# Norm, routing, residual and turns at other steps of the two expert mixtures

### What does this kernel compute?

```python
x = x + attention(layernorm(x))
x = x + ffn(layernorm(x))
x = x + state_space(layernorm(x))
x = x + ffn(layernorm(x))

def ffn(x):                                  # E = 16 experts, I = 64, D = 128
    router_logits = sigmoid(x @ gate_w + gate_b)
    expert_values, expert_indices = top_k(router_logits, k=2)
    expert_values = expert_values / sum(expert_values, axis=-1, keepdims=True)
    hg = einsum('bsd,edi->bsei', x, experts_wg)
    hu = einsum('bsd,edi->bsei', x, experts_wu)
    all_outputs = einsum('bsei,eid->bsed', silu(hg) * hu, experts_wd)
    selected = take_along_axis(all_outputs, expert_indices[..., None], axis=2)
    expert_weighted = sum(expert_values[..., None] * selected, axis=2)
    return x + mlp(x, shared_wg, shared_wu, shared_wd) + expert_weighted
```

### Which lines change?

Only the tables of steps and the function that reads them change; every engine issues the same instructions. In numbers of the running steps, for the groups whose pieces lie between steps: route2 of groups 1, 2, 3 goes from steps 2, 11, 20 to 1, 10, 19, and route3 from 3, 12, 21 to 2, 11, 20. The norm of groups 2 and 3 goes from 2 and 11 to 4 and 13, the residual from 3 and 12 to 5 and 14, the turn from 4 and 13 to 6 and 15, and the split (high, low) from 5 and 14 to 6 and 15. The next layer's norm, in mixture one, goes from 13, 22, 31 to 14, 23, 32, its turn from 15, 24, 33 to 17, 25, 34, and its split from 16, 25, 34 to 17, 25, 34. Group 0 and the norm of group 1 keep their places.

```diff
-PREPARE = dict(statistics=-21, root=-17, norm=-16, residual=-15, turn=-14, high=-13,
-               low=-13, logits=-10, sigmoid=-9, natural=-8, route1=-8, route2=-7, route3=-6, turn_w=-5, w_high=-5)
-
-FINISH = dict(add_up=0, statistics=2, root=4, norm=4, turn=6, high=7, low=7)
+PREPARE = dict(statistics=-21, root=-17, norm=-14, residual=-13, turn=-12, high=-12,
+               low=-12, logits=-10, sigmoid=-9, natural=-8, route1=-8, route2=-8, route3=-7, turn_w=-5, w_high=-5)
+
+FINISH = dict(add_up=0, statistics=2, root=4, norm=5, turn=7, high=7, low=7)
+
+FINISH_FIRST = dict(turn=8, high=8, low=8)
...
-SECOND = dict(norm=-5.8, turn=-4.5)
+OWN = {0: dict(norm=-16, residual=-15, turn=-14, high=-13, low=-13, route2=-7, route3=-6),
+       1: dict(norm=-5.8, residual=-6, turn=-4.5, high=-4, low=-4)}
...
                 if piece == "root" and n == 1:
                     at = PREPARE["sigmoid"]
-                if piece in SECOND and n == 1:
-                    at = SECOND[piece]
+                at = OWN.get(n, {}).get(piece, at)
                 found.append((at, piece, n, "prepare"))
             if piece in FINISH and (with_finish and n + 1 < GROUPS or piece == "add_up"):
-                found.append((FINISH[piece] + STEPS * (n + 1), piece, n, "finish"))
+                at = FINISH_FIRST.get(piece, FINISH[piece]) if n == 0 else FINISH[piece]
+                found.append((at + STEPS * (n + 1), piece, n, "finish"))
```

### What does the profiler show before the change?

One profiled execution on the slowest core, in us unless ns is written; L12 is line 12 of the kernel. 1 busy time (PEld: TensorE's weight loads), 2 busy tenths in 40 slices (PEclk: granted clock), 3 DMA queues, 4 the chain that ended last, 5 costly groups with the idle time before them and its releaser, 6 DMA issues. The chain is left out here.

```text
span 808.5 us, 14388 instructions
## 1 busy us (share of the span) xinstructions
PE 741.7 (92%) x5520; PEld 502.7 (62%) x5520; DVE 450.9 (56%) x1216; ACT 386.0 (48%) x476; POOL 423.7 (52%) x311
## 2 busy tenths in 40 slices
PE   2789999999999999999999998988799998678998
PEld 1456555655655655565565554977688864567887
DVE  5765665575675566566566611544654547555342
ACT  2346545555555655555555452353563444355421
POOL 3346765685675667648657664033535422254343
PEclk9799999999999999999999999999999999899999
DMA  2000000000000000000000001622223000033232
GB/s 65 8 1 1 8 2 1 8 1 1 9 1 1 8 1 1 9 1 2 1 1 12 17 2 39 155 84 84 71 84 105 1 1 0 24 101 102 75 99 79
DMA packets 29752, 25.56 MB, mean 32 GB/s; under 512 B 10162, under 2 KB 21236, under 8 KB 29684
## 3 DMA queue, kind: packets, MB, share of 16 engines
q1 hardware_dynamic: 29684, 24.64, 10.4%
HBM read 23.32 MB, written 1.31 MB: 30 GB/s over the span
## 5 line engine op out<-in xcount | busy, mean ns | idle before, releaser
L378 POOL TENSOR_TENSOR all_x<-all_x,at_probs 128x1024 f32<-128x1024 f32 (+3 forms) x128 | 216.4, 1691 | 35.7 <-ACT at_probs L453 21.1
L453 ACT ACTIVATE at_probs<-at_ring 128x1024 f32<-128x1024 f32 x144 | 147.2, 1023 | 114.1 <-PE at_ring L625 107.3
L498 DVE CUSTOM_DVE_ANT_0 at_ring<-at_ring,at_after_query 128x128 f32<-128x128 f32 (+3 forms) x256 | 119.5, 520 | 74.2 <-PE at_ring L590 74.2
L643 PE MATMUL at_out<-at_probs,at_k_nat 128*64 128x512 f32 (+3 forms) x768 | 140.3, 494 | 1.1 <-DVE a_attn_t L521 0.9
L1086 POOL TENSOR_TENSOR m_prod<-m_gate,m_wb 128x512 f32<-128x512 f32 x64 | 81.9, 1285 | 109.1 <-ACT m_gate L941 104.1
L378 POOL TENSOR_TENSOR all_x<-at_probs 128x768 f32<-128x768 f32 (+1 forms) x32 | 67.0, 2095 | 130.9 <-ACT at_probs L453 130.7
L995 DVE TENSOR_TENSOR m_hid<-m_prod,m_u 128x512 f32<-128x512 f32 x64 | 44.0, 687 | 88.5 <-POOL m_prod L1086 82.1
L643 PEld LDWEIGHTS at_out<-at_probs,at_k_nat 128*64 128x64 f32 x768 | 49.2, 136 | 69.9 <-issue 66.0
L494 DVE TENSOR_REDUCE at_half_max<-at_ring 128x2 f32<-128x1024 f32 x64 | 75.4, 1221 | 12.4 <-PE at_ring L590 12.4
L941 ACT ACTIVATE m_gate<-m_g 128x512 f32<-128x512 f32 x72 | 42.6, 598 | 79.3 <-PE m_g L853 78.8
L861 PEld LDWEIGHTS m_acc<-rest_wd,m_hid 128*128 128x128 f32 x576 | 76.5, 195 | 6.2
(11 more groups left out here) (234 smaller groups left out, 1282.8 us busy)
## 6 DMA issues: line engine op xcount, KB each, us to landing
m_wb<-m_wt_far SPq DMA_DIRECT2D x128, 128.0 KB, 2.9
all_x<-in_L_attn_a_x SPq DMA_DIRECT2D x8, 256.0 KB, 3.7
at_w_raw<-in_L_attn_a_W_qk SPq DMA_DIRECT2D x8, 128.0 KB, 2.6
out<-all_x SPq DMA_DIRECT2D x4, 256.0 KB, 3.3
a_room<-in_L_attn_a_W_out SPq DMA_DIRECT2D x1, 512.0 KB, 4.0
m_raw_wg<-in_L_ffn_experts_wg SPq DMA_DIRECT2D x1, 512.0 KB, 4.6
m_raw_wu<-in_L_ffn_experts_wu SPq DMA_DIRECT2D x1, 512.0 KB, 4.2
rest_wd<-in_L_ffn_experts_wd SPq DMA_DIRECT2D x1, 512.0 KB, 4.2
```

Source lines behind the costliest of these rows:

```text
L378: return pool.tensor_tensor(sums[:, :, a * P:b * P], left, right, ALU.add)
L453: act.activation(probs[:, :, slot * BANK:(slot + 1) * BANK], pair("S", unit, slot)[:, :, :], ACT.Exp, scale=BETA).then_inc(exp_done, 1)
L498: last = dve.tensor_tensor_reduce(out=sums_ps, in0=sums_ps, in1=after_query[:, BANK - w:BANK], scale=1.0, scalar=MASKED, op0=ALU.add, op1= ...
L643: last = pe.matmul(out_ps[rows(l), o:o + (b - a) * P], k_nat[g % 3][:, j, rows(l)], probs[:, l, at:at + (b - a) * P], start=(j == 0), stop ...
```

### How fast was the old version?

| | before |
|---|---|
| median of 3 runs | 809.27 us (809.16 to 810.39) |
| profiled execution | 810.24 us, span 808.5 us |
| PE (TensorE matmul) busy | 741.7 us (92%) |
| DVE (VectorE) busy | 450.9 us (56%) |
| POOL (GpSimd) busy | 423.7 us (52%) |
| ACT (ScalarE) busy | 386.0 us (48%) |
| L861 PE, down projections | 76.8 us, x576 |
| L1086 POOL, product with the routing weights | 81.9 us, x64 |
| L995 DVE, hidden tile | 44.0 us, x72 |

### Did it help?

Faster: a run takes 1.5% less time than it did.

The change takes the kernel from 809.21 to 796.71 us, medians of 4 runs each (796.36 to 797.62 after); the ratio is 0.9847, with a 95% interval of 0.9834 to 0.9861. The profiled execution took 797.62 us, with a span of 795.8 us (808.5 before).

The account below looks back on a forecast made before the run. TensorE was taken to bound the kernel, stopped mainly by the turn of the routing weights. Gains of 10.7, 1.5 and 3 us made 15, less 3 for new waits: 809.3 - 15 + 3 = 797 us, range 793.5 to 801.5.

Parts of the forecast that it names:

- both waits: TensorE's waits for the next group's normalized rows (1.54 us) and the routing weights (2.45 us more): neither should be left.
- Six of the seven waits at the turn of the weights: TensorE's turn of routing weights: of 12.5 us, six waits, 10.7 us, go; 1.74 us ahead of mixture two stays.
- The wait for the norm: TensorE's wait for the next group's normalized rows: its removal adds 1.5 us to the gain.
- The slow matmuls behind the gaps: TensorE matmuls after three or four of the gaps: about 1 us each, 3 us gained, estimated from 0.63 against 0.40 us.
- The new waits: Waits of TensorE newly made by the moved pieces: 3 us set against the gain.
- 0.5 us at the turn of the weights: Mixture one: statistics plus last routing piece may end about 0.5 us after TensorE wants them, the product being late already.
- roots, residual and norms that no longer lay inside a stall: Second norm's root, residual and norms, no longer inside a stall: each can hold a product back by some tenths.
- Turn, split and low part in one step: These pieces sharing a step cost little, since ScalarE's next gate waits for TensorE anyway.
- The other side: Roots, residual and same-step turn and split delay gate, product and hidden tile at every group: 812 us; slower given 0.02.

Follow-up runs that it names:

- routing half alone: Kernel before with only route2 and route3 of groups 1 to 3 one step earlier, norm, residual, turns and splits unmoved: 799.65 us, ratio 0.9893.
- norm half alone: Changed kernel with route2 and route3 back at the earlier kernel's steps, so only norm, residual, turn and split are moved: 801.15 us, ratio 0.9913.
- taps elsewhere: Changed kernel with GpSimd's scaling of the state-space taps moved from group 3's residual (step 14) to group 2's (step 5): 796.26 us, ratio 0.9848.

### Why was the prediction nearly right, and where it was not?

**The main cause.** TensorE, the busiest engine (92% of the span), asked for each group's routing weights before VectorE had them: 12.5 us of waits at the turn of the weights, in seven waits, of which the change leaves 1.9 us in two. With that turn put one step later for groups 1 to 3 and VectorE's order untouched, the kernel took 798.54 us against 809.03 us beside it: 10.5 us (interval 8.5 to 12.6), where the whole change gives 12.5. So the cause is that the request came ahead of the weights. That VectorE has the norm and the routing in one step matters chiefly because it makes the weights late; by itself it costs less, as the waits of that kernel show: 3.0 us more for hidden tiles, and the norm's wait of 1.5 us.

The profiled executions can be summed. For each mixture: from the first gate matmul of step 0 to the next stage's first projection or the end of the span, the waits that TensorE's timeline lists in it, and the rest (worked out; for the filled kernel the 24 and 19 further matmuls, 0.23 us from start to start, are taken off as well).

| kernel | mixture one: length, waits, rest | mixture two: length, waits, rest |
|---|---|---|
| before | 102.0, 8.9, 93.1 | 100.1, 7.0, 93.1 |
| changed | 94.9, 4.5, 90.4 | 94.2, 2.8, 91.4 |
| routing half alone | 96.9, 6.3, 90.6 | 95.3, 3.8, 91.5 |
| norm half alone | 97.2, 6.9, 90.3 | 96.5, 4.9, 91.6 |
| before, gaps filled | 100.1, 4.1, 90.5 | 98.6, 2.7, 91.5 |
| before, weights turned one step later for groups 1 to 3 | 96.9, 5.0, 91.9 | 94.8, 3.1, 91.7 |

So of the 13.0 us that the two mixtures lost in these executions, 8.6 are waits and 4.4 are matmuls at full clock instead of a lower one. The rest is nearly the same in every kernel whose clock was 1.00 through both mixtures, which is why the halves (the routing's move alone 8.8 us, the norm's alone 7.3 us) add up to more than the whole: both recover the clock, and their savings in waits, 5.8 and 4.1 us, overlap by 1.3 us. With the weights turned later, 7.8 us are waits and 2.6 us clock; its mixture one kept a stretch of lower clock (0.88 and 0.70 from 572 to 580 us), which makes its rest 91.9.

**What TensorE waited for, and that both waits would go.** Right, but for a small rest. Six of the seven waits at the turn of the weights were expected to go, 10.7 us; the total fell by 10.6 us, the one ahead of mixture two stayed (1.73 us), and 0.19 us was left at group 2, where 0.5 us had been allowed for. The wait for the norm, 1.5 us, went.

**The slow matmuls behind the gaps.** The mechanism was right and the term was mis-sized: 3 us were expected, from matmuls of 0.63 against 0.40 us, and the profiled executions show 4.4 us. Before, the granted clock was 0.58 to 0.84 in the stretches behind the waits of 2.19, 1.54 and 2.45, and 2.18 us, which is 1.2 GHz part of the time and 2.4 GHz for the rest, and the changed kernel had 1.00 in both mixtures. With useless matmuls in the gaps of the kernel before, the clock was 1.00 in the same stretches and the kernel took 807.46 us in place of 809.03. The Trainium skill says, in "TensorE: Matmul & The Clock Gate", section "What's actually happening", that the granted clock has two levels and follows how busy the engine has been; the filled kernel, busier in the gaps and at 1.00, agrees, and in windows of 1 us the kernel before shows 1.00 up to 550 us and 0.50 from 551 to 554 us.

In timed runs that filling was worth 1.6 us (interval 0.7 to 3.0), while the two mixtures of its profiled execution were 3.4 us shorter than before: 4.2 us of faster matmuls, less the 0.8 us that the filling cost. The lower clock itself was no chance of one execution, for every timed run of the filled kernel had a higher mean clock (0.983 to 0.987) than any of the kernel before (0.977 to 0.982). But the profiled pair overstates its worth: the execution of before was a long one (810.24 us against a median of 809.27), that of the filled kernel a short one (806.21 against 807.46). And the clock also varies where nothing was changed: between the mixtures, the profiled executions of the kernel before and of the changed one had a second stretch of lower clock ahead of mixture two (0.61 from 700 to 704 us before, 0.79 from 692 to 700 us after) and took 70.5 and 70.7 us there, five others 69.2 to 69.4 us. How much of the median's 12.5 us is clock stays open.

**The new waits.** The sum was near, 3 us for the 3.5 that the wait for hidden tiles rose (3.6 to 7.1 us), but this is partly luck, as their cause was for the larger part named wrongly. The prediction put them down to 0.5 us at the turn of the weights (0.19 us came) and to roots, residual and norms that no longer lay inside a stall. The larger part, 2.1 us, comes from the routing's own move: its second piece now stands behind the first, ahead of VectorE's next hidden tile, and the up projection that waits for this tile waited longer: from 1.05 to 1.21, from 0.57 to 0.74 and from nothing to 0.72 us in mixture one, and alike in mixture two (1.04 to 1.20, 0.55 to 0.72, nothing to 0.70). With the routing half alone these waits were there (1.20, 0.73 and 0.72 us in mixture one), with the norm half alone they were at the old sizes. The norm's move gave the other 1.4 us, in one wait at 581.03 us, and there the guess was half right: a norm was to hold a product back, but by some tenths. The next layer's norm ran 3.98 us while GpSimd ran the state-space taps, the residual and two products without a pause. With the taps elsewhere the norm took 3.31 us and the wait was 0.69 us.

**Turn, split and low part in one step.** That they would cost little is borne out: no wait for a high or low part appears in the running steps of the changed kernel.

**The other side.** The rival was that the moved pieces hold TensorE up at every group, for more than it waited before, and 812 us. It needed new waits beyond the 16.5 us of waits and slow matmuls that went; they came to 3.5 us.

The sum was 809.3 - 15 + 3 = 797 us; the profiled pair gives 10.6 + 1.5 + 4.4 us gained and 3.5 us lost, 13.0 us in the mixtures, and the medians 12.5 us.

### What carries over to other kernels?

When the busiest engine waits at one small instruction for a slower engine, look at both ends: the request can move later as well as the producer earlier, and here one step at the request was worth 10.5 us with nothing else touched, while the same move on group 0 as well delayed the first products and left 5.0 us of that. Count a gap on TensorE as its length and the slower matmuls behind it, and expect two fixes that close the same gaps to add up to less than their sum. A piece taken out of a crowded step lands in another one: price the wait that it makes there from the step's own slack.

### What did the runs show of the hardware?

Some of VectorE's instructions are held for as long as GpSimd's `tensor_tensor` beside them runs. The share of the routing, 128x8, took 0.17 us with GpSimd idle and 1.23 us beside a residual. The kernel before, VectorE at groups 2 and 3, then GpSimd beside the first:

```profile
575.76 1.23 DVE L1042 TENSOR_TENSOR m_share<-m_top,m_rec 128x8 f32<-128x8 f32 x1
...
601.79 0.17 DVE L1042 TENSOR_TENSOR m_share<-m_top,m_rec 128x8 f32<-128x8 f32 x1
```

```profile
575.71 1.26 POOL L1095 TENSOR_TENSOR rest_xr<-all_x,m_before_xn 128x512 f32<-128x512 f32 x1 [0.74 <-DVE m_before_xn L96]
```

The share began 0.05 us behind the residual and ended 0.02 us behind it. Others are not held: the hidden tile took 0.67 to 0.69 us in all 64 of the changed kernel, and a reciprocal of 128x4 took 0.17 us at 576.15 us there, with GpSimd's taps running from 575.47 to 577.79 us. A norm of four tiles took 1.12 us with GpSimd idle and 2.01, 3.31 and 3.98 us beside its work. The Trainium skill says in "SBUF — State Buffer", section "SBUF: two separate sides", that VectorE and GpSimd share a pair of ports as an exclusive lock, held for the whole instruction, where the VectorE instruction has two inputs in SBUF or uses both ports in a faster mode; the share, with two inputs in SBUF, agrees. It makes the length of a piece on VectorE depend on the step in which it lands, so a duration read in one step is no price for another.

TensorE's granted clock fell behind short idle times: behind single waits of 2.18 and 2.19 us, behind 1.54 and 2.45 us close together, and, with the weights turned later, behind 1.53 us and then 0.96 us. It did not fall behind another wait of 2.18 us in the same execution, nor behind 1.50 and 0.77 us with the routing's half alone, nor behind single waits of 1.24 and 1.53 us with the norm's half alone. Filling the gaps with useless matmuls made the kernel 0.23% faster.
